# Layer 1's expert stage of an attention, mixer and MoE kernel: register loads without an assertion and once a step on TensorE, down weights in two loads, more small matmuls, routing tables compared with constants in PSUM

## The chip, the cores and the metric

One core of a Trainium2 chip runs the whole program; the other cores are idle. The metric is the device time of one execution in microseconds (us). The engines are TensorE (PE, its weight loads PEld), VectorE (DVE), ScalarE (ACT), GpSimd (POOL) and SyncE (SP, which here only issues transfers). Each has a sequencer of its own that takes its instructions in order; the sequencer's own instructions (register operations, waits) are listed in the profile with a q behind the engine's name (PEldq, DVEq).

## The reference, cut to what matters

Four sequences of 256 tokens with 256 features go through two layers. Layer 0 is a cross attention (16 heads over a context of 128 features) and a mixture of experts, layer 1 a state-space mixer and a second mixture of experts. This is the second mixture, which the change is mostly about:

```python
router_logits = x @ gate_w.T                      # 1024 tokens, 32 experts
topk_w, topk_idx = jax.lax.top_k(softmax(router_logits), 4)
topk_w = topk_w / (sum(topk_w) + 1e-20)
out = sigmoid(x @ shared_expert_gate_w.T) * shared_ffn(x)
for each expert e:
    gate, up = split(x @ gate_up_proj[e].T, 96)
    out = out + comb[:, e] * ((silu(gate) * up) @ down_proj[e].T)
```

Layer 0's mixture has 64 experts, the best four of each token, 64 hidden features, at most 64 tokens to an expert, and a shared part as well. All values are float32.

## The kernel before, in words

The program is one block for each engine, written out by hand, with semaphores between them. The attention of layer 0 runs beside the scans of layer 1's mixer; then come layer 0's experts, the mixer's gate, and layer 1's experts.

**Layer 1's routing.** After the norm, TensorE makes the logits (`route`, L861) and goes on with the shared expert (`shared`, L888, and `shared_out`, L909). Meanwhile VectorE (`feed_forward`, L1586) finds the four best experts of each token, counts the tokens of each expert, and gives each of the 4,096 pairs of token and choice a slot (`place`, L1649). Slots lie in spans of 64 (`BLOCK`), each span belonging to one expert; there are 96 spans. `slots_ready` counts to 1 for the first choices and to 2 for the rest. From then on GpSimd writes the rows of `xn` to their slots in DRAM with 32 indirect transfers (L644), each incrementing `scattered`. VectorE next compares `iota_j` with the ends of the experts' spans (L1684, `behind`) and writes into `blk_e` (L1689) which expert each span belongs to. Then it compares `iota_j` and `iota_p` with the slots' parts (L1698 `block_hot`, L1700 `place_hot`), multiplies (L1704, L1707), and TensorE multiplies the two tables (L930, `rows_of_slots`), from which VectorE makes the rows to which each slot's result is to be put (`rows`, L1709; `rows_ready`). Layer 0 runs the same lines with 64 experts and 32 blocks, without `behind`.

**Weights.** SyncE loads all gate and up weights of layer 1 in one transfer (L442) and all down weights in another (L458) that waits for `rows_ready`, since `down1_w` lies over the routing tables in SBUF (`onehot` and `prod` under its first half, `place_hot`, `block_hot` and `block_rows` under its second).

**Layer 1's expert steps.** A step (24 of them) is 256 slots, that is four spans with an expert each. ScalarE loads the tokens of the first eight steps (L1316) once all 32 scatters have landed; SyncE loads those of the others (L451). TensorE (`steps1`, L1043) does in each step s, in this order: `turn(s + 1)` (four transposes of tokens, L945), `gate_up1(s)` (L997), `turn_hidden(s - 1)` (two transposes, L1009), `down1(s - 2)` (L1024). Of the four spans, the even ones take their weights straight out of the table of all weights, at an address computed from the expert's number; the odd ones take a copy that VectorE (`copy_gate_up`, L1783) and ScalarE (`copy_down`, L1301) have made at a fixed place. Every engine that needs the numbers loads them into registers:

```python
def step_experts(engine, s):
    return nc.values_load_multi_w_load_instructions(
        blk_e[0:1, bass.ds(s * STEP_SPANS, STEP_SPANS)], engines=[engine], min_val=0, max_val=E1 - 1)[1]
```

This is line 260: one load of four registers, and for each of the four three register operations and an assertion that it lies between 0 and 31. TensorE does it twice a step, ahead of `gate_up1` and ahead of `down1`; VectorE and ScalarE once. ScalarE further copies the turned tokens, applies SiLU, copies the turned hidden values; VectorE multiplies gate and up (`product`, L1760) and copies the results out of PSUM (`copy_y`, L1773); GpSimd stores them with two indirect transfers a step (`store`, L608). After the last store the results are loaded back and combined (L461, L1813).

**Small matmuls.** `keep_warm` (L682) issues matmuls of 128 by 128 whose result nobody reads. Ahead of layer 1's experts there are 14 of them, directly behind `rows_of_slots` (L1091), into bank 0.

## Time and profile before

| what | us |
| --- | --- |
| median of 3 executions | 693.65 |
| lowest, highest of the three | 692.46, 696.07 |
| the profiled execution, its own time | 694.01 |
| its span in the profile | 692.2 |
| TensorE busy | 546.5 (79%) |
| VectorE busy | 398.7 (58%) |
| ScalarE busy | 356.6 (52%) |
| GpSimd busy | 333.1 (48%) |

Times in the rows below count from the start of the span, and the profiled execution took 1.8 us more than the span. A row of the timeline gives the start, the duration, engine, line, operation, output and inputs, count, and in brackets the idle time of the engine ahead of it with what ended it; this is inferred from semaphores, and "issue" means that the engine waited for nothing that the profile shows. Matmuls are pipelined and their ends are modelled, so the distance from start to start says more than a duration. All ScalarE instructions carry the line of a helper, L1120. The granted clock is 1.00 at TensorE's full 2.4 GHz and 0.50 at 1.2 GHz.

### The profile page before, as it was taken

How to read it: one execution, taken by the hardware profiler on the slowest of the kernel's cores; microseconds unless marked ns; L12 is line 12 of the kernel's file. 1: busy time of each engine (PE TensorE's matmuls, PEld its weight loads, DVE VectorE, ACT ScalarE, POOL GpSimd, SP SyncE). 2: the span in 40 equal slices, each digit the busy share in tenths (PEclk: the TensorE clock that was granted, in tenths of full speed). 3: DMA queues.
4: the chain of work that ended last, by engine and by line, in shares of the span. 5: the costliest groups of instructions: out<-in, count | busy, mean ns of one | idle time of the engine just before them, and what ended most of it. 6: DMA issues, size and time to landing. Idle time of an engine off the chain costs nothing.

```text
span 692.2 us, 10994 instructions
## 1 busy us (share of the span) xinstructions
PE 546.5 (79%) x3336; PEld 397.2 (57%) x3336; DVE 398.7 (58%) x944; ACT 356.6 (52%) x843; POOL 333.1 (48%) x256
## 2 busy tenths in 40 slices
PE   6998999999999999878999581079993487777700
PEld 4965777887788777554488461076473354444400
DVE  3742256787888799998934232596863033333334
ACT  4756798888998989962214220232320244444301
POOL 1000003776877788844377777210687134444423
PEclk9999999999999999999999986589998599999955
DMA  7778700113113231106427921980127733321063
GB/s 267 262 259 294 260 0 2 62 63 120 61 62 120 61 122 62 62 1 253 173 81 255 385 87 69 315 292 1 39 81 217 244 107 105 98 76 46 30 196 107
DMA packets 53232, 93.38 MB, mean 135 GB/s; under 512 B 5536, under 2 KB 41784, under 8 KB 52928
## 3 DMA queue, kind: packets, MB, share of 16 engines
q1 hardware_dynamic: 44096, 75.05, 31.9%
q0 software_dynamic: 6912, 15.61, 6.9%
q10 hardware_dynamic: 2176, 2.10, 1.0%
q8 instruction: 27, 0.44, 0.3%
q14 instruction: 21, 0.17, 0.1%
HBM read 68.62 MB, written 27.39 MB: 139 GB/s over the span
## 4 chain that ended last, share of the span: by engine, by line


## 5 line engine op out<-in xcount | busy, mean ns | idle before, releaser
L611 POOL DMA_INDIRECT results_dram<-yb,row_put x80 | 79.3, 991 | 85.9 <-DVE yb L1779 45.4
L570 POOL TENSOR_TENSOR y_ssm<-y_ssm,weighted 128x1024 f32<-128x1024 f32 x32 | 75.7, 2369 | 42.8 <-DVE weighted L1482 42.5
L1476 DVE TENSOR_TENSOR_SCAN bank<-bank,drive 128x512 f32<-128x512 f32 x64 | 78.5, 1227 | 2.0 <-POOL drive L551 0.3
L551 POOL TENSOR_TENSOR drive<-du_sb,b_bc 128x1024 f32<-128x1024 f32 x32 | 75.8, 2369 | 2.3 <-DMA c_bc<-bc_dram 2.2
L1120 ACT ACTIVATE probs<-probs,negmax 128x256 f32<-128x256 f32 x128 | 63.3, 501 | 8.0 <-DVE negmax L1455 7.9
L782 PE MATMUL bank<-vo_w,attT 128*128 128x256 f32 x256 | 60.8, 380 | 3.1 <-ACT attT L1120 2.5
L1120 ACT ACTIVATE xbT<-bank 128x512 f32<-128x512 f32 x40 | 23.7, 594 | 75.4 <-PE bank L945 74.5
L830 PE MATMUL bank<-probsT,ctxN_cur 128*128 128x512 f32 x128 | 60.6, 595 | 1.3 <-ACT probsT L1120 1.3
L774 PE MATMUL bank<-ctxT,qT 128*128 128x256 f32 (+1 forms) x256 | 60.8, 380 | 0.0
L768 PE MATMUL bank<-xnT,qk_w 128*128 128x256 f32 (+1 forms) x256 | 60.5, 379 | 0.0
L768 PEld LDWEIGHTS bank<-xnT,qk_w 128*128 128x128 f32 x256 | 48.6, 190 | 19.0 <-issue 13.9
L904 PE MATMUL bank<-xnT,shared_w 128*128 128x512 f32 x128 | 59.2, 621 | 0.0
L1120 ACT ACTIVATE probs<-probs,rowinv 128x256 f32<-128x256 f32 x128 | 54.3, 500 | 0.4 <-DVE rowinv L1463 0.4
L774 PEld LDWEIGHTS bank<-ctxT,qT 128*128 128x128 f32 x256 | 48.4, 190 | 9.2 <-ACT qT L1120 2.3
L1455 DVE CUSTOM_DVE_ANT_0 probs<-bank,mask_cur 128x256 f32<-128x256 f32 x128 | 46.6, 420 | 10.8 <-issue 10.8
L782 PEld LDWEIGHTS bank<-vo_w,attT 128*128 128x128 f32 x256 | 46.1, 190 | 9.1 <-ACT attT L1120 3.3
L686 PE MATMUL bank<-ident 128*128 128x128 f32 x176 | 24.6, 307 | 30.4 <-DMA xb<-results_dram 28.3
L1120 ACT ACTIVATE probsT<-bank 128x512 f32<-128x512 f32 x64 | 34.7, 594 | 26.7 <-PE bank L817 26.4
L997 PE MATMUL bank<-ew,xbT 128*64 x192 | 38.4, 346 | 11.9 <-DVE hshT L1787 7.4
L644 POOL DMA_INDIRECT slots_dram<-xn,slot_i x32 | 39.7, 1241 | 14.3 <-issue 9.5
L1779 DVE COPY yb<-bank 128x512 f32<-128x512 f32 x40 | 27.5, 688 | 32.5 <-DMA results_dram<-yb,row_put 28.1
L1482 DVE TENSOR_TENSOR weighted<-bank,c_bc 128x512 f32<-128x512 f32 x64 | 44.3, 692 | 3.0
(187 smaller groups left out, 1088.3 us busy)
## 6 DMA issues: line engine op xcount, KB each, us to landing
ew<-in_experts_w SPq DMA_DIRECT2D x16, 768.0 KB, 8.6
b_bc<-bc_dram SPq DMA_DIRECT2D x16, 512.0 KB, 3.7
c_bc<-bc_dram SPq DMA_DIRECT2D x16, 512.0 KB, 4.8
slots_dram<-zeros SPq DMA_DIRECT2D x3, 2048.0 KB, 16.1
ew<-in_experts_gu SPq DMA_DIRECT2D x1, 6144.0 KB, 25.5
fold_w<-in_fold_w SPq DMA_DIRECT2D x8, 640.0 KB, 6.4
results_dram<-zeros SPq DMA_DIRECT2D x2, 2048.0 KB, 16.3
hshT<-results_dram SPq DMA_DIRECT2D x8, 512.0 KB, 5.5
```

The lines of the kernel that those rows point to most:

```text
L551: nc.gpsimd.tensor_tensor(drive[:, c, :], du_sb[:, c, :], b_bc[:, BC_BUF[j], :], ALU.mult).then_inc(drive_set, 1)
L570: nc.gpsimd.tensor_tensor(y_ssm[:, c, :], y_ssm[:, c, :], weighted[:, c, :], ALU.add).then_inc(y_added, 1)
L611: nc.gpsimd.indirect_dma_start(out=moe.results, out_offset=bass.IndirectOffsetOnAxis(ap=row_put[:, 2 * s + u:2 * s + u + 1], axis=0), in_= ...
L768: ins = mm(bank[into][:, j * SEQ:(j + 1) * SEQ], qk_w[:, hp, j, c, :], xnT[:, c, bass.ds(b * SEQ, SEQ)], start=(c == 0), stop=(c == DC - 1))
L774: ins = mm(bank[1 + j // 2][:, j % 2 * SEQ:(j % 2 + 1) * SEQ], qT[:, hp % 2, j * P:(j + 1) * P], ctxT[:, bass.ds(b * SEQ, SEQ)], start=Tru ...
L782: ins = mm(bank[6][:, a * D:(a + 1) * D], attT[:, hp % 2, (2 * j + a) * P:(2 * j + a + 1) * P], vo_w[:, hp, j, :], start=(hp == 0 and j == ...
L830: ins = mm(bank[TURNED_BANK][:], ctxN_cur[:, s, :], probsT[:, hp % 2, s, :], start=(s == 0), stop=(s == 1))
L904: ins = mm(bank[first + h][:], shared_w[:, w * 1024 + c * SHARED + j * P: w * 1024 + c * SHARED + (j + 1) * P], xnT[:, c, h * 512:(h + 1) ...
L1120: return nc.scalar.activation(out_, in_, func, **kw)
L1455: ins = v.tensor_tensor_reduce(out=probs[:, hp % 2, j, :], in0=bank[1 + j // 2][:, j % 2 * SEQ:(j % 2 + 1) * SEQ], in1=mask_cur[:, 0:SEQ], ...
L1476: v.tensor_tensor_scan(bank[STATE_BANK][:], bank[DECAY_BANK[h]][:], drive[:, c, r], 0.0, ALU.mult, ALU.add).then_inc(scan_done, 1)
L1482: v.tensor_tensor(weighted[:, c, r], bank[STATE_BANK][:], c_bc[:, BC_BUF[j], r], ALU.mult).then_inc(product_set, 1)
```

## The change

It has five parts.

1. **Register loads.** The assertion and its register operations are left out on all three engines. TensorE loads once a step, from a new table `pair_e` whose four entries for step s are the even spans' experts of step s and those of step s - 2; `down1(s - 2)` uses the last two. The last two `down1` have a load each. VectorE writes `pair_e` with a memset and two copies more.
2. **Down weights** come in two transfers of 16 experts each: the first waits for `slots_ready` alone, the second for `rows_ready` as before. Both are awaited where the one was.
3. **Small matmuls.** The 14 behind `rows_of_slots` become 24 that wait for the first 28 scatters and for the shared part's additions, and 24 more that wait for the last four scatters (a semaphore of their own), all into bank 7.
4. **Constants in PSUM.** ScalarE copies `iota_p` and `iota_j` into bank 0 in both layers, after the norm's copies; in layer 0 it first waits for the last scan's product, whose bank that is. The comparisons L1684, L1698 and L1700 read them there.
5. VectorE waits for the tables (`table_set`) ahead of those comparisons.

```diff
-        "layer 1's tokens": 14}
+        "layer 1's last scatters": 24, "layer 1's tokens": 24}
+LATE_SCATTERS = 4
+TABLE_BANK = 0
...
+        pair_e = sb("pair_e", [1, SPANS + 2 * STEP_SPANS], I32)
...
-        def step_experts(engine, s):
+        def four_experts(engine, table, s):
 
             return nc.values_load_multi_w_load_instructions(
-                blk_e[0:1, bass.ds(s * STEP_SPANS, STEP_SPANS)], engines=[engine], min_val=0, max_val=E1 - 1)[1]
+                table[0:1, bass.ds(s * STEP_SPANS, STEP_SPANS)], engines=[engine], min_val=0, max_val=E1 - 1,
+                skip_runtime_bounds_check_because="the table is clamped to the experts where it is written")[1]
...
             def load_down1():
+                half = E1 // 2
+
+                def load(part):
+                    sp.dma_start(down1_w[0:H1, part * half * D:(part + 1) * half * D].rearrange("p (e d) -> p e d", d=D),
+                                 t["experts1_d"][part * half:(part + 1) * half].rearrange("e p d -> p e d")
+                                 ).then_inc(down1_loaded, 16)
+
+                sp.wait_ge(moe1.slots_ready, 2)
+                load(0)
                 sp.wait_ge(moe1.rows_ready, 1)
-                sp.wait_ge(moe1.slots_ready, 2)
-                sp.dma_start(down1_w[0:H1, 0:E1 * D].rearrange("p (e d) -> p e d", d=D),
-                             t["experts1_d"].rearrange("e p d -> p e d")).then_inc(down1_loaded, 16)
+                load(1)
...
-                            ).then_inc(moe.scattered, 16)
+                            ).then_inc(moe.scattered if c < KT - LATE_SCATTERS else late_scattered, 16)
...
-                def gate_up1(s, k, first):
+                def gate_up1(s, k, first, e):
                     parity = k % 2
-                    e = span_experts(s)
...
-                                     gu1_w[:, bass.ds(e[2 * u], 1), :, c, :].rearrange("p e w f -> p (e w) f"))
+                                     gu1_w[:, bass.ds(e[u], 1), :, c, :].rearrange("p e w f -> p (e w) f"))
...
-                def down1(s, k, first):
+                def down1(s, k, first, e):
                     parity = k % 2
-                    e = span_experts(s)
...
-                            w = odd_down[0:H1, k % 4, u, :] if q else down1_w[0:H1, bass.ds(e[2 * u] * D, D)]
+                            w = odd_down[0:H1, k % 4, u, :] if q else down1_w[0:H1, bass.ds(e[2 + u] * D, D)]
...
-                        gate_up1(s, k, first and k < 2)
+                        e = four_experts(mybir.EngineType.PE, pair_e, s)
+                        gate_up1(s, k, first and k < 2, e)
...
-                    down1(moe.steps - 2, AHEAD - 2, False)
-                    down1(moe.steps - 1, AHEAD - 1, False)
+                    for s in (moe.steps - 2, moe.steps - 1):
+                        down1(s, s % AHEAD, False, four_experts(mybir.EngineType.PE, pair_e, s + 2))
...
                     rows_of_slots(moe)
-                    keep_warm(bank[0], WARM["layer 1's tokens"])
+                    pe.wait_ge(moe.scattered, 16 * (KT - LATE_SCATTERS))
+                    pe.wait_ge(moe.sh_y_added, 4)
+                    keep_warm(bank[7], WARM["layer 1's last scatters"])
+                    pe.wait_ge(late_scattered, 16 * LATE_SCATTERS)
+                    keep_warm(bank[7], WARM["layer 1's tokens"])
                 experts(moe)
...
+                    act.wait_ge(product_set, 4 * STATE)
                 else:
                     norm_std(4)
                     norm_copy(n)
+                run(bank[TABLE_BANK][:, 0:P], iota_p[:], ACT.Copy)
+                run(bank[TABLE_BANK][:, P:P + SPANS], iota_j[:], ACT.Copy).then_inc(table_set, 1)
...
-                    act.wait_ge(moe.scattered, 16 * KT)
+                    act.wait_ge(moe.scattered, 16 * (KT - LATE_SCATTERS))
+                    act.wait_ge(late_scattered, 16 * LATE_SCATTERS)
...
-                    steps.wait(v.tensor_tensor(behind, iota_j[0:1, :].unsqueeze(2).broadcast_to([1, SPANS, E]),
+                    dve.wait_ge(table_set, 2)
+                    steps.wait(v.tensor_tensor(behind, bank[TABLE_BANK][0:1, P:P + SPANS].unsqueeze(2).broadcast_to([1, SPANS, E]),
...
+                    steps.mark(v.memset(pair_e[:], 0))
+                    steps.wait(v.tensor_scalar(blk_e[:, 0:SPANS], blk_ef[:], float(E - 1), None, ALU.min))
+                    even = blk_e[:, 0:SPANS].rearrange("p (s u q) -> p s u q", u=2, q=2)[:, :, :, 0]
+                    pairs = pair_e[:].rearrange("p (s w u) -> p s w u", w=2, u=2)
+                    v.tensor_copy(pairs[:, 0:moe.steps, 0], even).then_inc(moe.blocks_ready, 1)
+                    v.tensor_copy(pairs[:, 2:, 1], even).then_inc(moe.blocks_ready, 1)
...
-                steps.mark(v.tensor_tensor(block_hot[:, :, 0:B], iota_j[:, 0:B].unsqueeze(1).broadcast_to([P, KT, B]),
+                dve.wait_ge(table_set, 1 if moe is moe0 else 2)
+                steps.mark(v.tensor_tensor(block_hot[:, :, 0:B],
+                                           bank[TABLE_BANK][:, P:P + B].unsqueeze(1).broadcast_to([P, KT, B]),
                                            part_f[:, 0, :].unsqueeze(2).broadcast_to([P, KT, B]), ALU.is_equal))
-                v.tensor_tensor(place_hot[:], iota_p[:].unsqueeze(1).broadcast_to([P, KT, P]),
+                v.tensor_tensor(place_hot[:], bank[TABLE_BANK][:, 0:P].unsqueeze(1).broadcast_to([P, KT, P]),
```

## Rows read from the trace of the kernel before

**Rows 1.** Timeline, TensorE, one step of layer 1's experts (start us, us)
```profile
603.33 0.66 PE L945 MATMUL bank<-ident,xb 128*128 128x128 f32 x4
...
604.43 0.37 PE L997 MATMUL bank<-ew,xbT 128*64 x1 [0.44 <-DVE hshT L1787]
...
605.88 0.42 PE L1009 MATMUL bank<-ident,h_tok 128*96 128x128 f32 x2
...
606.74 0.42 PE L1024 MATMUL bank<-down_w,hT 96*64 x1 [0.43 <-ACT hT L1120]
...
607.75 0.66 PE L945 MATMUL bank<-ident,xb 128*128 128x128 f32 x4
```

**Rows 2.** Line 260, 604.6 to 607 us: count, ns min/median/max, first and last start
```profile
L260 PEldq FUSED_REGOPS  x4: 146/148/151, 605.4 to 606.2; - x4
...
L260 PEldq SEQ_ASSERT  x4: 18/18/18, 605.6 to 606.4; - x4
...
L260 PEldq TENSOR_LOAD <-blk_e x1: 333/333/333, 605.0 to 605.0; - x1
```

**Rows 3.** Busy by stretch: PE, PEld, DVE, ACT, POOL, clock, DMA share, GB/s
```profile
600.00:610.00 10.00, 8.08 (x72) 5.28 (x74) 3.38 (x9) 4.14 (x11) 3.93 (x4) 1.00 0.32 97
```

**Rows 4.** Timeline, TensorE, a step of layer 0's experts
```profile
370.38 0.60 PE L945 MATMUL bank<-ident,xb 128*128 128x128 f32 x4
...
370.91 1.15 PE L962 MATMUL bank<-xbT,ew 128*64 128x64 f32 x32
```

**Rows 5.** Timeline, GpSimd, four of layer 1's 32 scatters
```profile
492.97 3.55 POOL L644 DMA_INDIRECT slots_dram<-xn,slot_i  x1 [0.30 <-issue]
...
512.67 4.03 POOL L644 DMA_INDIRECT slots_dram<-xn,slot_i  x1 [0.30 <-issue]
...
517.01 1.36 POOL L644 DMA_INDIRECT slots_dram<-xn,slot_i  x1 [0.30 <-issue]
...
538.03 0.98 POOL L644 DMA_INDIRECT slots_dram<-xn,slot_i  x1 [0.30 <-issue]
```

**Rows 6.** Timeline, VectorE, ahead of and beside those scatters
```profile
487.46 0.42 DVE L1645 TENSOR_TENSOR cum<-bank,first_slot 128x256 f32<-128x256 f32 x1
...
487.92 0.42 DVE L1652 TENSOR_TENSOR prod<-onehot,cum 128x256 f32<-128x256 f32 x1
...
492.31 3.34 DVE L1684 TENSOR_TENSOR xb<-iota_j,blk_end 1x3072 f32<-1x3072 f32 x1
...
511.43 4.42 DVE L1700 TENSOR_TENSOR place_hot<-iota_p,part_f 128x4096 bf16<-128x4096 f32 x1
...
515.76 1.75 DVE L1704 TENSOR_TENSOR block_rows<-block_hot,row_high 128x1536 bf16<-128x1536 bf16 x1
```

**Rows 7.** DMA issues: KB, us to landing; then scatters of 527 to 532
```profile
down_w<-in_experts_d SPq DMA_DIRECT2D x1, 3072.0 KB, 17.7
...
DMA to landing us min/median/max: 6.0/6.6/7.4
```

**Rows 8.** Timeline, VectorE, layer 0's routing
```profile
345.26 0.69 DVE L1678 TENSOR_TENSOR hshT<-sh_silu,sh_up 128x512 f32<-128x512 f32 x1 [0.37 <-ACT sh_silu L1120]
```

**Rows 9.** Timeline, TensorE, small keep-warm matmuls, two records each
```profile
448.31 8.47 PE L686 MATMUL bank<-ident 128*128 128x128 f32 x60 [28.30 <-DMA xb<-results_dram]
...
522.47 3.36 PE L686 MATMUL bank<-ident 128*128 128x128 f32 x28
```

**Rows 10.** Timeline, TensorE: first transposes, gate_up1 of steps 0, 3, down1 of 21
```profile
545.42 1.94 PE L945 MATMUL bank<-ident,xb 128*128 128x128 f32 x8 [19.59 <-DMA xb<-slots_dram]
...
548.22 0.58 PE L997 MATMUL bank<-ew,xbT 128*64 x1 [0.85 <-ACT xbT L1120]
...
559.06 0.37 PE L997 MATMUL bank<-ew,xbT 128*64 x1 [0.37 <-issue]
...
651.78 0.42 PE L1024 MATMUL bank<-down_w,hT 96*64 x1 [0.42 <-ACT hT L1120]
```

**Rows 11.** Busy TensorE, granted clock, DMA share, GB/s, one stretch
```profile
550.00:552.00 2.00, 2.00 (x12) 0.50 1.07 348
```

More of the change, by code:

```diff
@@ L350, in program @@
         gu1_loaded, down1_loaded = sem("gu1_loaded"), sem("down1_loaded")
+        late_scattered = sem("late_scattered")
+        table_set = sem("table_set")
         odd_gu_copied, odd_down_copied = sem("odd_gu_copied"), sem("odd_down_copied")
@@ L978, in down0 @@
                     ins.then_inc(moe.y_done, 1)
-                def span_experts(s):
-                    return step_experts(mybir.EngineType.PE, s)
-                def gate_up1(s, k, first):
+                def gate_up1(s, k, first, e):
                     parity = k % 2
-                    e = span_experts(s)
                     pe.wait_ge(moe.xt_copied, s + 1)
@@ L1053, in steps1 @@
                         if not (first and k < 2):
-                            down1(s - 2, (k - 2) % AHEAD, first and k < 4)
+                            down1(s - 2, (k - 2) % AHEAD, first and k < 4, e)
                 if moe is moe1:
@@ L1059, in experts @@
                     pe.wait_ge(moe.rows_ready, 1)
-                    pe.wait_ge(moe.blocks_ready, 1)
+                    pe.wait_ge(moe.blocks_ready, 2)
                 turn(0, 0, 0, True)
@@ L1063, in experts @@
                     pe.wait_ge(gu1_loaded, 16)
-                    pe.wait_ge(down1_loaded, 16)
+                    pe.wait_ge(down1_loaded, 32)
                 steps = steps0 if moe is moe0 else steps1
@@ L1301, in copy_down @@
                 def copy_down(s, k):
-                    e = step_experts(mybir.EngineType.Activation, s)
+                    e = four_experts(mybir.EngineType.Activation, blk_e, s)
                     if not (isinstance(s, int) and s < 4):
@@ L1327, in feed_forward @@
                     act.wait_ge(moe.sh_y_added, 4)
-                    act.wait_ge(down1_loaded, 16)
-                    act.wait_ge(moe.blocks_ready, 1)
+                    act.wait_ge(down1_loaded, 32)
+                    act.wait_ge(moe.blocks_ready, 2)
                 copy_turned(0, 0)
@@ L1687, in feed_forward @@
                     steps.mark(v.memset(blk_e[:, SPANS:], 0))
-                    steps.settle()
-                    v.tensor_scalar(blk_e[:, 0:SPANS], blk_ef[:], float(E - 1), None, ALU.min).then_inc(moe.blocks_ready, 1)
+                    steps.mark(v.memset(pair_e[:], 0))
[4 more added lines that the diff above has]
+                    v.tensor_copy(pairs[:, 2:, 1], even).then_inc(moe.blocks_ready, 1)
                 if moe is moe1:
@@ L1783, in copy_gate_up @@
                 def copy_gate_up(s, parity):
-                    e = step_experts(mybir.EngineType.DVE, s)
+                    e = four_experts(mybir.EngineType.DVE, blk_e, s)
                     for u in range(2):
@@ L1793, in feed_forward @@
                     dve.wait_ge(gu1_loaded, 16)
-                    dve.wait_ge(moe.blocks_ready, 1)
+                    dve.wait_ge(moe.blocks_ready, 2)
                     for s in range(2):
```

## The prediction

> **What bounds the kernel now.** The page's chain of waits is empty for this kernel, so I followed the end back through the timeline. First the timeline of TensorE in layer 1's experts: a step takes 607.75 - 603.33 = 4.42 us, and its four groups start 1.10, 1.45, 0.86 and 1.01 us apart [rows 1]. The reader is to see two things: behind both short groups of transposes stands a gap of 0.44 us ahead of the next group, and the cause in brackets is wrong there. By the waits in the code `gate_up1` and `down1` need copies made a whole step earlier; what stands between is line 260. Second, the instructions of that line: ahead of `down1` TensorE's sequencer starts the load of four registers at 605.0 and ends the last assertion at 606.4, 1.40 us; 1.0 us of it begins with the first check at 605.4 [rows 2]. There are two such runs a step, 2.8 us of 4.42. I read two facts from this. The load at 605.0 begins before the transposes ahead of it start on the array, at 605.88 [rows 1, 2]: the sequencer runs some 0.9 us ahead, so a load costs only what is longer than that lead. And the sequencer alone fills the step: 2.8 us of loads, the rest issues matmuls and waits. Third, the busy times: TensorE is busy 81% at full clock, ScalarE 41%, GpSimd 39%, VectorE 34% [rows 3]. Nothing else is near its limit.
>
> Ahead of the experts, TensorE stands idle 19.6 us until the first tokens come, at 545.42 [rows 10]. They wait for the 32 scatters of GpSimd, whose last ends at 538.03 + 0.98 = 539.01 [rows 5].
>
> **Register loads.** With one load and no assertion the sequencer needs 4.42 - 1.40 - 1.0 = 2.0 us a step, so the array sets the pace, and I price the step by its groups. Transposes to `gate_up1`: the same pair of groups without a register load between them stands in layer 0, 370.91 - 370.38 = 0.53 us [rows 4]. `gate_up1` to the hidden transposes 1.45, unchanged; `down1` to the next transposes 1.01, unchanged [rows 1]. Hidden transposes to `down1` is shown nowhere without a load: two transposes instead of four, so no less than half of 0.53, 0.27, and no more than the group's whole 0.42 [rows 1]; I take 0.36. Sum 3.35 us (3.26 to 3.41). From `gate_up1` of step 3 to `down1` of step 21 it is 651.78 - 559.06 = 92.72 us now [rows 10], 20 steps of 4.52 and a last piece of 2.31. Then it is 20 x 3.35 + 1.45 + 0.36 = 68.8: **23.9 us saved**. VectorE and ScalarE lose their assertions too; nobody waits for that, since both have a whole step of slack. What is late next is the array itself. GpSimd's two stores a step take 2 x 1.29 = 2.6 us (0.98 of work and 0.30 of issue [rows 5]), below 3.35. Everything behind `down1` of step 21 (stores, loads of results, sums) stays as long as it is.
>
> **The first steps.** `gate_up1` of steps 0 to 3 start 559.06 - 548.22 = 10.84 us apart [rows 10], mostly at half the clock [rows 11]. By the groups above at full clock it is 1.98 + 2.34 + 3.35 = 7.7: 3.2 saved; bounds 1.6 (if the clock is low again) and 3.2. From the first transposes to the first `gate_up1` it is 2.80 us at half the clock [rows 10]; two groups of transposes take half at full clock and the copy between stays, I take 1.4 saved (bounds 0 and 1.4).
>
> **Scatters.** Two of them are stretched where VectorE compares two tensors in SBUF: 3.55 us beside L1684 and 4.03 beside L1700, against 0.98 [rows 5, 6], 5.6 us together. With one operand in PSUM I take this as gone. L1704 keeps both in SBUF; it costs a scatter only 0.38 now (1.36 against 0.98 [rows 5]), because GpSimd came late to it; it can cost up to its 1.75 [rows 6]. L1684 took 3.34 us and cost 2.57, about three quarters of its length; by that L1704 costs 1.3, 0.9 more than now. The short stretch beside L1698, some 0.5, goes as well. I take 5.3 us gained (4.2 to 6.1: L1704 at its full length, and nothing against). The Trainium skill (SBUF — State Buffer, "SBUF: two separate sides") states that the port pair shared by VectorE and GpSimd is locked for the whole instruction and that the loser fully blocks. By that rule the gain would be 4.2 and the forecast 1.1 us later; the trace shows the blocking, but not over the full length. Do the comparisons get slower with a PSUM operand? L1645 reads PSUM and L1652 only SBUF, both 256 elements, both 0.42 us [rows 6]: I take nothing (bounds 0 and 0.1 each, what such short rows could hide). In layer 0 the rows for the tokens are due when ScalarE has done its SiLU, for which VectorE waits 0.37 us [rows 8]; there the change brings 0 (bounds: 0.4 either way). ScalarE's table copies and its new wait, and VectorE's memset and two copies (0.2 us each at most), lie in idle time: ScalarE has only the SiLU of the shared expert queued behind them and waits for TensorE's products there, and VectorE waits for that SiLU. If that cover went they would cost 0.5 us a layer.
>
> **Down weights.** The one transfer takes 17.7 us, beside which scatters take 6.0 to 7.4 us to land [rows 7]. In halves, the first lies under the routing, and the second takes about half as long, some 9 us, and ends about with the last scatter. It is no term of the sum, for the wall of small matmuls ends later than both (below); without that wall the tokens would come a little sooner.
>
> **Small matmuls.** This is where the scatters' gain goes. The last scatter starts at 532.7, the 28th four times 1.29 earlier, 527.6, and lands 6.0 later, 533.6 [rows 7] (bounds 528.6, right after its own 0.98, and 535.0). TensorE has been idle since `rows_of_slots`, 522.5 [rows 9], and I take it as cold, as it was after the idle time ahead of 548 [rows 10, 11]: 30 small matmuls from cold took 8.47 us, 14 at full clock 3.36, 0.24 each [rows 9], so 24 take 8.47 - 6 x 0.24 = 7.0. The last scatters have landed by then, and 24 more take 5.8. The first transposes start at 533.6 + 7.0 + 5.8 = 546.4, against 545.42: **1.0 us lost** (bounds: 4.0 gained; 3.5 lost, if it lands at 535.0 and the clock rises 1.1 us later). The tokens could be there 5.3 us earlier than now and wait. The removed 14 stood in idle time.
>
> **Sum**, against the profiled execution's 694.01 us: - 23.9 - 3.2 - 1.4 + 1.0 = - 27.5, so 666.5 us. The median of the runs shown, 693.65, is 0.4 lower; I leave that in the range.
>
> **The rivals.**
> 1. The load that is left is not covered: the lead of 0.9 us came from the sequencer's own pace and is not there when the array sets it. Then its 0.33 us [rows 2] stands in every step, 3.7 us. Against it: the load begins before the transposes that it follows. 20 x 0.35 = 7 us less, 673.5.
> 2. The wall of small matmuls is longer: the 28th scatter lands late, or the clock stays low through most of the first 24 (0.48 each, 11.5 instead of 7.0). 4.5 us more, 671; with both, 673.
> 3. The step is not set by register loads at all, and another engine's wait takes their place at today's 4.5 us. Only the warm start is left: - 3.2 - 1.4 + 1.0, 690.4. If assertions were not what is long and only the second load went, the sequencer would need 3.0, still below 3.35, so that form gives the forecast. Against it: the busy shares [rows 3] and 2.8 us of line 260.
> 4. Slower: VectorE reads constants in PSUM at a fraction of its pace. The place is layer 0's routing, where 128 x 5,120 elements are compared and every us beyond a slack of 0.4 goes to the tokens, and layer 1's, 8,704 more ahead of `rows_ready`. To eat 27.5 us it takes some 2 ns an element more, three times today's 1.08 (4.42 us for 4,096 [rows 6]); from there on the kernel is slower, at four times by 14 us, 708. Against it: the two rows of 0.42.
>
> **How the numbers follow.** Forecast 0.75, rival 1 0.11, rival 2 0.07, rival 3 0.03, rival 4 0.02, and 0.02 for rival 3 with the longer wall, 695. The forecast's own terms at their good ends give 6.8 us less (1.8 by 3.26 a step, 5.0 by the start) and 660; at their bad ends 7.8 more (1.2 by 3.41 a step, 3.0 by the first steps, 2.5 by the start, 1.1 by L1704) and 674. The range takes in rivals 1 and 2 and a little for groups that pack closer than priced: 658 to 677, which leaves out less than 2 in 10. Faster by over 0.5% (3.5 us), about what a measurement of this kernel can tell from no change, is the forecast with rivals 1 and 2: 0.93. Within 0.5% are rival 3 and half of its form with the wall, 0.04; slower 0.03.
>
> **What would show it.** Steps of 3.3 to 3.4 us between transposes, with TensorE busy over 95%; on its sequencer one load a step, of 0.33 us, and no checks. Scatters of 0.98 beside L1684 and L1700, a stretched one beside L1704, the last ending at 533 to 535. Two blocks of small matmuls ending near 546, the second one after the last scatter has landed, and then full clock from the first step. Steps of 3.7 mean rival 1; steps over 4 with TensorE idle prove the sequencer story wrong; a first transposes' start after 550 is rival 2; L1700 above 5 us is rival 4's start.

## The result, and the profile after

The changed kernel takes 667.34 us in the median of four executions (663.97 to 670.54), against 694.73 for the kernel before (692.46 to 696.07): a ratio of 0.9608, 95% interval 0.9548 to 0.9668. The forecast was 666.5, with a range of 658 to 677. The profiled execution took 670.54 us with a span of 668.7; it is the longest of the four, and its rows are below. Lines have moved: the transposes L945 are now L958, `gate_up1` L997 is L1005, `turn_hidden` L1017, `down1` L1031, the scatters L657, the small matmuls L699, the token loads L1332, the register loads L263, and the comparisons L1684, L1698, L1700 are L1702, L1721, L1724 (L1704 is L1728).

First the timeline of TensorE in layer 1's experts, one step, which answers to [rows 1].

```profile
619.72 0.66 PE L958 MATMUL bank<-ident,xb 128*128 128x128 f32 x4
620.31 0.38 PE L1005 MATMUL bank<-ew,xbT 128*64 x1
...
621.76 0.42 PE L1017 MATMUL bank<-ident,h_tok 128*96 128x128 f32 x2
622.11 0.43 PE L1031 MATMUL bank<-down_w,hT 96*64 x1
...
623.13 0.66 PE L958 MATMUL bank<-ident,xb 128*128 128x128 f32 x4
```

The step is 3.41 us, its groups 0.59, 1.45, 0.35 and 1.02 us apart. The two gaps behind the groups of transposes are gone. The instructions of the register line in the same step, answering to [rows 2], and the busy times, answering to [rows 3]:

```profile
L263 PEldq TENSOR_LOAD <-pair_e x1: 328/328/328, 621.0 to 621.0; - x1
L263 ACTq TENSOR_LOAD <-blk_e x1: 308/308/308, 622.2 to 622.2; - x1
```

```profile
600.00:610.00 10.00, 10.00 (x90) 6.28 (x90) 4.54 (x13) 6.08 (x15) 5.80 (x6) 1.00 0.18 62
```

One load of 0.33 us, no assertion, and a TensorE that is busy 10.00 of 10.00 us at the full clock. The load at 621.0 is for the `gate_up1` that follows the transposes of 623.13: the sequencer now runs more than 2 us ahead. From `gate_up1` of step 3 (559.03) to `down1` of step 21 (628.19) it is 69.16 us instead of 92.72.

The start of the experts, answering to [rows 9, 10], and TensorE's clock in that time (stretch, PE, PEld, DVE, ACT, POOL, clock, DMA share, GB/s), answering to [rows 11]:

```profile
536.23 13.83 PE L699 MATMUL bank<-ident 128*128 128x128 f32 x96 [11.71 <-DMA slots_dram<-xn,slot_i]
549.89 1.04 PE L958 MATMUL bank<-ident,xb 128*128 128x128 f32 x8
551.35 0.37 PE L1005 MATMUL bank<-ew,xbT 128*64 x1 [0.42 <-ACT xbT L1132]
```

```profile
540.00:542.00 2.00, 2.00 (x12) 2.00 (x11) 0.00 (x0) 0.00 (x0) 0.00 (x0) 0.50 0.89 271
542.00:544.00 2.00, 2.00 (x19) 2.00 (x19) 0.00 (x0) 0.00 (x0) 0.00 (x0) 0.94 0.95 272
544.00:546.00 2.00, 2.00 (x21) 2.00 (x20) 0.00 (x0) 0.00 (x0) 0.00 (x0) 1.00 0.88 305
```

The 48 small matmuls (96 records) stand directly ahead of the experts. They begin at half the clock, which rises at about 542.2, 6.0 us after their start (0.94 from 542 to 544 is 1.76 us of 2 at the full clock). The first `gate_up1` follows the first transposes by 1.46 us (2.80 before), and the first four `gate_up1` take 7.68 us (10.84 before).

The scatters of GpSimd, and what VectorE does beside them, answering to [rows 5, 6]:

```profile
494.85 0.98 POOL L657 DMA_INDIRECT slots_dram<-xn,slot_i  x1 [0.31 <-issue]
...
513.64 0.98 POOL L657 DMA_INDIRECT slots_dram<-xn,slot_i  x1 [0.30 <-issue]
...
518.80 1.45 POOL L657 DMA_INDIRECT slots_dram<-xn,slot_i  x1 [0.31 <-issue]
...
534.88 0.98 POOL L657 DMA_INDIRECT slots_dram<-xn,slot_i  x1 [0.30 <-issue]
```

```profile
494.19 3.34 DVE L1702 TENSOR_TENSOR xb<-bank,blk_end 1x3072 f32<-1x3072 f32 x1
...
513.31 4.41 DVE L1724 TENSOR_TENSOR place_hot<-bank,part_f 128x4096 bf16<-128x4096 f32 x1
517.64 1.75 DVE L1728 TENSOR_TENSOR block_rows<-block_hot,row_high 128x1536 bf16<-128x1536 bf16 x1
```

The comparisons have `bank` among their inputs, keep their lengths to 0.01 us, and the scatters beside them take 0.98 us. L1728 reads two tensors in SBUF, and the scatter beside it takes 1.45. The last scatter ends 44.13 us after the first one starts, 49.17 before. The second half of the down weights, issued at 525.99, answering to [rows 7]:

```profile
down_w<-in_experts_d SPq DMA_DIRECT2D x1, 1536.0 KB, 10.0
```

**How runs are compared from here on.** The first scatter starts anywhere from 487.6 to 493.2 us in the fourteen profiles, whatever the kernel. TensorE's granted clock differs from execution to execution: the profile in which the first scatter is latest (e10_nowall_down_late, 493.16) has the lowest mean clock, 0.904, and the one with the highest, 0.927 (e6_w14_0), has it at 487.85. The spread is more than several of the effects sought, so the segments below count from the start of the first scatter, and the medians stand beside them. What follows `down1`(21) takes 40.4 us before, 40.5 after and 39.1 to 41.9 in the others, with no cause traced; the totals hold that too. Each ratio is to the kernel before, run again beside each group of experiments.

| kernel | last scatter ends | token loads issued | first transposes | gate_up1, steps 0 to 3 | gate_up1(3) to down1(21) | median |
| --- | --- | --- | --- | --- | --- | --- |
| before | 49.17 | 52.64 | 55.58 | 10.84 | 92.72 | 694.7 |
| after | 44.13 | 45.65 | 58.16 | 7.68 | 69.16 | 667.3 |
| e1_checks | 44.64 | 46.95 | 57.15 | 8.19 | 69.16 | 668.5 |
| e2_two_loads | 44.77 | 47.62 | 57.27 | 7.69 | 69.15 | 668.9 |
| e3_both | 44.01 | 45.66 | 56.55 | 9.09 | 92.44 | 693.3 |
| e4_sbuf | 48.65 | 50.17 | 57.65 | 7.68 | 69.16 | 669.8 |
| e8_down_late | 44.77 | 50.46 | 57.72 | 7.68 | 69.16 | 668.8 |
| e5_w24_0 | 44.13 | 45.65 | 50.97 | 7.68 | 69.16 | 662.2 |
| e6_w14_0 | 44.12 | 45.65 | 49.31 | 7.69 | 69.15 | 659.5 |
| e12_w10_0 | 44.14 | 45.65 | 48.59 | 7.69 | 69.16 | 657.1 |
| e7_w0_0 | 44.76 | 46.29 | 49.23 | 8.21 | 69.16 | 658.8 |
| e9_nowall_sbuf | 49.30 | 50.81 | 53.66 | 8.32 | 69.16 | 666.6 |
| e10_nowall_down_late | 44.76 | 50.41 | 53.40 | 9.42 | 69.15 | 664.9 |
| e11_nowall_both | 49.71 | 54.02 | 57.06 | 9.69 | 69.16 | 668.2 |

### The profile page after: what moved, and what is told of

Same layout as the page of the kernel before. It is cut to its first block, busy times and chain, and to the rows that moved or that the text cites. A ratio compares the mean times of both kernels' runs of the same rounds, so it can differ in the third digit from the quotient of the medians.

```text
span 668.7 us, 10335 instructions
## 1 busy us (share of the span) xinstructions
PE 556.3 (83%) x3404; PEld 411.1 (61%) x3404; DVE 398.2 (60%) x947; ACT 358.2 (54%) x847; POOL 324.5 (49%) x256
## 4 chain that ended last, share of the span: by engine, by line
## 5 line engine op out<-in xcount | busy, mean ns | idle before, releaser
L699 PE MATMUL bank<-ident 128*128 128x128 f32 x244 | 35.6, 318 | 41.6 <-DMA xb<-results_dram 27.7
L1132 ACT ACTIVATE xbT<-bank 128x512 f32<-128x512 f32 x40 | 23.6, 595 | 85.7 <-PE bank L958 85.7
L795 PE MATMUL bank<-vo_w,attT 128*128 128x256 f32 x256 | 62.5, 388 | 1.2 <-ACT attT L1132 0.7
L699 PEld LDWEIGHTS bank<-ident 128*128 128x128 f32 x244 | 34.9, 233 | 42.1 <-DMA xb<-results_dram 28.1
L1803 DVE COPY yb<-bank 128x512 f32<-128x512 f32 x40 | 27.4, 686 | 32.2 <-DMA results_dram<-yb,row_put 30.9
L1794 DVE TENSOR_TENSOR h_tok<-h_silu,bank 128x192 f32<-128x192 f32 x24 | 8.5, 354 | 59.9 <-ACT h_silu L1132 59.9
```

Of the source, the lines that this page charges most:

```text
L699: mm(free_bank[:, 0:P], ident[:], ident[:], start=True, stop=True)
L795: ins = mm(bank[6][:, a * D:(a + 1) * D], attT[:, hp % 2, (2 * j + a) * P:(2 * j + a + 1) * P], vo_w[:, hp, j, :], start=(hp == 0 and j == ...
L1132: return nc.scalar.activation(out_, in_, func, **kw)
```

## Experiments on the register work

**Assertions back, one load a step.**

```diff
-                table[0:1, bass.ds(s * STEP_SPANS, STEP_SPANS)], engines=[engine], min_val=0, max_val=E1 - 1,
-                skip_runtime_bounds_check_because="the table is clamped to the experts where it is written")[1]
+                table[0:1, bass.ds(s * STEP_SPANS, STEP_SPANS)], engines=[engine], min_val=0, max_val=E1 - 1)[1]
```

> The changed kernel with the assertions put back on all three engines; TensorE still loads once a step. Theory (the array sets the pace, the sequencer only has to stay ahead of it): one run of load and checks was 1.40 us of sequencer time before the change, and before the change the sequencer filled the whole step of 4.42 us with two of them. With one it needs 4.42 - 1.40 = 3.02 us, less than the array's 3.41. So the step stays at 3.41 us, gate_up1(3) to down1(21) stays at about 69.2 us, and the total is that of the changed kernel, 667 +- 2. Then it is the second load with its checks that cost the time, and the assertions cost nothing by themselves. Rival (every register operation longer than the sequencer's lead of about 0.9 us shows on the array, since the lead is not won back within a step): 1.40 - 0.9 = 0.5 us a step, a step of 3.9 us, 79 instead of 69.2 us, total 678 to 680.

Measured: 668.51 us (667.10 to 672.42), ratio to before 0.9607 (0.9567 to 0.9647), the changed kernel's own. The register line over about two steps of TensorE, then the transposes' timeline:

```profile
L263 PEldq FUSED_REGOPS  x8: 146/148/156, 601.5 to 605.6; - x8
L263 PEldq SEQ_ASSERT  x8: 18/18/18, 601.7 to 605.8; - x8
...
L263 PEldq TENSOR_LOAD <-pair_e x2: 333/333/333, 601.0 to 604.3; - x2
```

```profile
602.96 0.66 PE L957 MATMUL bank<-ident,xb 128*128 128x128 f32 x4
606.37 0.66 PE L957 MATMUL bank<-ident,xb 128*128 128x128 f32 x4
```

All of it is there once a step, and the step is still 3.41 us. Only the first steps are 0.5 us longer (8.19 against 7.68 for `gate_up1` of steps 0 to 3), which would fit a lead that has yet to build up; nothing here tests that. The theory holds; the rival (0.5 us in every step) does not.

**Two loads a step, no assertions.**

```diff
-                            down1(s - 2, (k - 2) % AHEAD, first and k < 4, e)
+                            down1(s - 2, (k - 2) % AHEAD, first and k < 4, four_experts(mybir.EngineType.PE, pair_e, s))
```

> The changed kernel, without assertions, but TensorE loads the four registers twice a step again (a second load of the same entries ahead of down1). Theory: the sequencer needs 2.0 + 0.4 = 2.4 us of the array's 3.41, so nothing changes: step 3.41, gate_up1(3) to down1(21) 69.2 us, total 667 +- 2. Rival (a load is exposed where only a short group of transposes stands ahead of it, two instead of four ahead of down1): the load's 0.33 us shows in every step, 3.75 us, 76 instead of 69.2, total about 674.

Measured: 668.85 us (667.70 to 670.32), ratio 0.9613 (0.9574 to 0.9652), steps of 3.40 us. Its transposes and its register line over about two steps:

```profile
602.34 0.66 PE L958 MATMUL bank<-ident,xb 128*128 128x128 f32 x4
605.74 0.66 PE L958 MATMUL bank<-ident,xb 128*128 128x128 f32 x4
```

```profile
L263 PEldq TENSOR_LOAD <-pair_e x5: 328/331/333, 600.8 to 607.3; - x5
```

A load behind only two transposes shows nowhere either. The difference of 1.5 us from the changed kernel's median is within the spread of both, and the segments of the experts' steps show none of it.

**Both edits together.**

> The changed kernel with the assertions back and with two loads a step on TensorE, so the register work of the kernel before in the otherwise changed kernel. Theory (whichever of sequencer and array is slower sets the step): the step is back at 4.4 to 4.5 us, gate_up1(3) to down1(21) at 92 to 93 us, gate_up1(0) to gate_up1(3) at some 10 us, total 691 to 693. With e1 and e2 both at the changed kernel's time this is not additive: 0 + 0 gives 24. Rival (costs add): the excess of this kernel is the sum of the excesses of the other two. Second rival (something else of the change shortened the step, such as the constants or the small matmuls): the step stays below 4 us.

Measured: 693.30 us (690.73 to 695.89, ten executions), ratio 0.998 (0.9949 to 1.0011). The timeline of the transposes, and the register line in about one and a half steps:

```profile
604.42 0.66 PE L957 MATMUL bank<-ident,xb 128*128 128x128 f32 x4
608.89 0.65 PE L957 MATMUL bank<-ident,xb 128*128 128x128 f32 x4
```

```profile
L263 PEldq FUSED_REGOPS  x13: 146/151/151, 599.9 to 606.7; - x13
L263 PEldq SEQ_ASSERT  x12: 18/18/18, 600.1 to 606.6; - x12
...
L263 PEldq TENSOR_LOAD <-pair_e x3: 330/336/352, 601.5 to 606.0; - x3
```

A step takes 4.47 us again, and `gate_up1`(3) to `down1`(21) 92.44. Two edits that each cost nothing in that segment cost 23.3 us together. That is what a maximum of two paths looks like: by subtraction, an estimate from [rows 1, 2], the sequencer needs about 3.0 us of the array's 3.41 with one run of checks, and 4.4 with two. It also settles that the other four parts of the change bring little together: this kernel has them all, and its ratio to before cannot be told from 1. They need not be small each, as the experiments below show. The median is 0.3 us above what the theory allowed.

## Experiments on the start of the experts

**Comparisons from SBUF again**, with the small matmuls in place.

```diff
-                    steps.wait(v.tensor_tensor(behind, bank[TABLE_BANK][0:1, P:P + SPANS].unsqueeze(2).broadcast_to([1, SPANS, E]),
+                    steps.wait(v.tensor_tensor(behind, iota_j[0:1, :].unsqueeze(2).broadcast_to([1, SPANS, E]),
...
-                                           bank[TABLE_BANK][:, P:P + B].unsqueeze(1).broadcast_to([P, KT, B]),
+                                           iota_j[:, 0:B].unsqueeze(1).broadcast_to([P, KT, B]),
...
-                v.tensor_tensor(place_hot[:], bank[TABLE_BANK][:, 0:P].unsqueeze(1).broadcast_to([P, KT, P]),
+                v.tensor_tensor(place_hot[:], iota_p[:].unsqueeze(1).broadcast_to([P, KT, P]),
```

> The changed kernel with the three comparisons reading their constants in SBUF again; ScalarE's copies to PSUM stay. Theory (an instruction of VectorE that reads two tensors in SBUF holds GpSimd up at its own SBUF access; with one operand in PSUM it does not): the scatters beside L1702 and L1724 take 3.5 and 4.0 us again instead of 0.98, GpSimd's 32 scatters are some 5 us longer in sum, the last one ends near 541 instead of 535.9, and the small matmuls and all behind them start some 5 us later: total 672 +- 2. VectorE's comparisons keep their lengths, 3.34 and 4.42 us, and layer 0 starts its expert steps within 0.4 us of where it does now. Rival (the stretch comes from elsewhere, such as from what ScalarE does now): scatters stay at 0.98 and the total at 667. Second rival (the start is set by something else than the scatters): the scatters are longer and the total stays at 667.

Measured: 669.82 us (667.90 to 670.76), ratio 0.9632 (0.9590 to 0.9674). Two of its scatters and its small matmuls, in the timeline:

```profile
494.68 3.55 POOL L657 DMA_INDIRECT slots_dram<-xn,slot_i  x1 [0.30 <-issue]
...
513.72 4.03 POOL L657 DMA_INDIRECT slots_dram<-xn,slot_i  x1 [0.30 <-issue]
```

```profile
536.53 12.83 PE L699 MATMUL bank<-ident 128*128 128x128 f32 x96 [12.84 <-DMA slots_dram<-xn,slot_i]
```

The stretches are back to the hundredth (3.55 and 4.03, as in [rows 5]), so the PSUM operand is what took them away. But the experts did not start 5 us later, and the total is just below the theory's 670 to 674; the first transposes even came 0.5 us earlier, the small matmuls taking 12.8 us instead of 13.8. The second rival was right for the start: the small matmuls began 44.98 us after the first scatter, against 44.50. Why the 28th scatter did not land later although GpSimd reached it 4.5 us later is the next experiment's subject.

**Both halves of the down weights after `rows_ready`.**

```diff
-                load(0)
                 sp.wait_ge(moe1.rows_ready, 1)
+                load(0)
                 load(1)
```

> The changed kernel with both halves of the down weights issued after rows_ready, so the same 3,072 KB at the same place as in the kernel before. Theory (the wall of small matmuls ends later than both): the transfer takes 17 to 18 us from about 526 and ends at about 544, beside it scatters land 6 to 8 us after issue, and the total stays at 667 +- 1.5, as the wall ends at 549.9. Rival (the 28th scatter lands later beside the longer transfer, or the tokens' loads do): the small matmuls start 1 to 2 us later and the total is 669.

Measured: 668.75 us (666.55 to 672.26), ratio 0.9650 (0.9607 to 0.9694). The last scatter ended 44.77 us after the first, but the token loads were issued at 50.46 instead of 45.65. The view of the scatters' line, time from issue to landing of the last one, here and then in the changed kernel:

```profile
L657 POOL DMA_INDIRECT slots_dram<-xn,slot_i x1: 984/984/984, 533.4 to 533.4; - x1
...
DMA to landing us min/median/max: 6.6/6.6/6.6
```

```profile
L657 POOL DMA_INDIRECT slots_dram<-xn,slot_i x1: 983/983/983, 534.9 to 534.9; - x1
...
DMA to landing us min/median/max: 2.4/2.4/2.4
```

The last scatter lands 2.4 us after its start in the changed kernel, where the transfer of the down weights ends 1.1 us after that start, and 6.6 in this one, where the transfer runs on. That isn't all that counts: in e1 and e2 the last scatter, started within 0.2 us of the transfer's end, landed after 3.2 and 3.8 us, and their token loads came at 46.95 and 47.62; the cause of that stays open. In the changed kernel the second half runs from 526.0 for 10.0 us, until 536.0: the 28th scatter, started at 529.72, is held up by it, and the small matmuls start at 536.23, 6.5 us later. In the kernel with SBUF comparisons that half ran from 525.2 for 10.1 us, the 28th scatter started at 534.06 and landed 2.5 us later, at 536.5, so the start stayed. So the late transfer is hidden by the small matmuls: they began 0.6 us later (45.13 against 44.50 after the first scatter), but the first transposes did not come later (57.72 against 58.16). The total, 668.75, is 0.25 above the theory's range and as near to the rival's 669, so it is the segments that decide.

**Fewer small matmuls.** Counts behind the 28th and behind the last scatter: 24 and 0, then 14 and 0, then none.

```diff
-        "layer 1's last scatters": 24, "layer 1's tokens": 24}
+        "layer 1's last scatters": 24, "layer 1's tokens": 0}
```

> The changed kernel without the second block of 24 small matmuls; the first block stays. The changed kernel's blocks run from 536.2 to about 549.9 us; the clock is 0.50 until 542.1 and the second block takes 24 x 0.24 = 5.8 us at full clock, while the tokens of the first step land at about 542. Theory (the wall of small matmuls is what the experts wait for): the first transposes start 5.8 us earlier, near 544, the clock is already up, and the total is 5.8 lower: 661.5 +- 2. Rival (the tokens or the first weight copies are late, and the wall only fills a wait): the start moves by less than 2 us and the total stays above 665.

> The changed kernel with 14 small matmuls behind the first 28 scatters and none behind the last four. Cold ones take 0.48 us, so 14 take 5.9 to 6.7 us and the block ends at about 542.5, about when the tokens land and about when the clock rises. Theory: the first transposes start some 7 us earlier than in the changed kernel, at full clock or within 1 us of it, total 660 +- 2. Rival (transfers beside the first steps, or a clock that falls back, take the gain): the first steps are longer, gate_up1(0) to gate_up1(3) above 9 us instead of 7.7, and the total is no better than with the 24 of the run before, 661 to 664.

> The changed kernel without any small matmul ahead of layer 1's experts. Theory: the first transposes start when the tokens are there, about 542, but TensorE is cold: gate_up1(0) to gate_up1(3) as before the change, partly at half the clock, 10 instead of 7.7 us, and the way from transposes to gate_up1 2.8 instead of 1.46. So 7.8 - 2.3 - 1.3 = 4.2 us less than the changed kernel, total 663, above that of the run with 14. Rival (the small matmuls bring nothing, since the tokens' copies on ScalarE set the first steps): total 660, the same as with 14. Second rival (without them the clock stays low for much of the experts' stage): total above 670.

Measured: 662.24 us (0.9535, 0.9508 to 0.9563), 659.46 (0.9510, 0.9479 to 0.9541) and 658.78 (0.9497, 0.9459 to 0.9535). The theory of the wall holds: the first transposes came 7.2, 8.9 and 8.9 us earlier. The first of the three gained 1.4 more than the second block's 5.8: 0.35 because its first block began sooner (44.15 against 44.50), the rest because the clock rose sooner in it. The last one's 658.78 is nearer its first rival's 660 than the theory's 663. The rival's reason, that ScalarE's copies set the first steps, is not shown by that: part of those steps ran at half the clock and was longer. What the small matmuls are worth was overrated: without any, I had expected 10 us for the first four `gate_up1` and 2.8 to the first; it was 8.21 and 2.05. The timeline and the clock of that kernel:

```profile
537.03 1.94 PE L958 MATMUL bank<-ident,xb 128*128 128x128 f32 x8 [17.10 <-DMA xb<-slots_dram]
```

```profile
538.00:540.00 2.00, 1.90 (x11) 1.34 (x11) 0.00 (x0) 1.57 (x3) 0.00 (x0) 0.50 0.93 285
540.00:542.00 2.00, 2.00 (x20) 1.39 (x20) 0.35 (x1) 1.42 (x3) 0.00 (x0) 0.95 1.06 361
```

The experts' own work brings the clock up some 3.2 us after its start (0.95 from 540 to 542), and those 3.2 us at half speed cost 0.5 + 0.6 = 1.1 us in the two segments. The 48 small matmuls take 13.7 us to save that.

This kernel also shows what L1728 can cost a scatter, with VectorE's row first and GpSimd's behind it:

```profile
513.05 1.75 DVE L1728 TENSOR_TENSOR block_rows<-block_hot,row_high 128x1536 bf16<-128x1536 bf16 x1
```

```profile
513.36 2.30 POOL L657 DMA_INDIRECT slots_dram<-xn,slot_i  x1 [0.30 <-issue]
```

The scatter takes 2.30 us, not the 1.45 of the changed kernel, though neither line was edited: here GpSimd came to it early in L1728. Of the ten kernels with constants in PSUM, five show 2.30 (e1, e2, e7, e8, e10; last scatter ending at 44.64 to 44.77) and five 1.44 or 1.45 (44.01 to 44.14). Which of the two comes does not follow from the edits (e1 and e2 alone show the long one, e3, which has both edits, the short one), and 0.6 us between two rows of the table can be that alone.

**No small matmuls, with the comparisons from SBUF, with the down weights late, and with both.**

> The kernel without small matmuls (the run with none, 658.8 us) and with the three comparisons reading SBUF again. With the wall of small matmuls this edit cost only 2.5 us in total, and the start of the wall did not move, though GpSimd's last scatter ended 4.5 us later; the loads of the tokens were issued 50.2 instead of 45.7 us after the first scatter. Theory (the wall hid it): without the wall the first transposes follow the loads of the tokens, so they move by the whole 4.5 us, from 49.2 to 53.7 us after the first scatter, total 663.3 +- 1.5. Rival (something else holds the start): total within 1 us of 658.8.

> The kernel without small matmuls and with both halves of the down weights issued after rows_ready. With the wall the total stayed, but the loads of the tokens were issued 50.5 instead of 45.7 us after the first scatter, although GpSimd's last scatter ended where it did. Theory (a scatter issued beside the transfer of the down weights lands only about when that transfer does, so a later or longer transfer holds the tokens up; the wall hid it): the first transposes move from 49.2 to about 53.5 to 54 us after the first scatter, total 663.5 +- 1.5. Rival (the landing does not depend on the transfer): total within 1 us of 658.8.

> The kernel without small matmuls, with both of these edits: comparisons from SBUF and down weights late. Theory (the later of two ends counts: scatters end at 48.7 us and land 1.5 us later, or the down weights land at about 52): the loads of the tokens are issued at 52 to 52.6 us after the first scatter, as in the kernel before (52.6), the first transposes start at 55.5 and the total is 665 to 665.5, that is 6.5 above 658.8 and not 4.5 + 4.8 = 9.3. Rival (the two add): 668.

Measured: 666.60 us (0.9594, 0.9557 to 0.9631), 664.89 (0.9565, 0.9525 to 0.9604) and 668.22 (0.9611, 0.9573 to 0.9649). The first transposes moved from 49.23 to 53.66 and 53.40 us after the first scatter: 4.4 and 4.2 us, as both theories had it. Each edit that the small matmuls hid is visible without them. The first total missed its range by 1.8 us: the first scatter of its profile started at 491.41 against 487.80. These 3.6 us lie ahead of layer 1's edited lines, but the edit changes layer 0's comparisons too, and there its share is about 0.5 us (see the last point on the prediction); the rest is the spread described above.

The landing of the last scatter in the kernel with the late down weights:

```profile
L657 POOL DMA_INDIRECT slots_dram<-xn,slot_i x2: 983/984/984, 535.6 to 536.9; - x2
...
DMA to landing us min/median/max: 6.5/6.5/6.6
```

With both edits the transposes moved by 7.8 us, between the 6.3 of the theory and the 8.6 of the rival, and the total is the rival's. One part of it is visible: in that profile VectorE had to wait 1.36 us for a SiLU of the shared expert between its two products, which it had not in the others, so that `rows_ready` and the down weights came 1.7 us later. Without some 1.3 us for that it would be 6.5, an estimate. The same pair of edits with small matmuls is clearer, since the kernel before is that pair: token loads at 45.65 without either, 50.17 with the one, 50.46 with the other, 52.64 with both. So 4.5 and 4.8 give 7.0, not 9.3: two ends of which mostly the later counts. Of the 4.8, 0.6 is the last scatter's later end in e8. How far that holds without the small matmuls stays open.

**Ten small matmuls, for the time that is free anyway.**

> The changed kernel with 10 small matmuls behind the first 28 scatters and none behind the last four. At half the clock they take 4.8 us from 44.5 us after the first scatter and end at 49.3, when the tokens land, so they hide behind the transfer. Theory: first transposes at 49.3, as without small matmuls, and the clock rises earlier than without them, gate_up1(0) to gate_up1(3) 7.7 instead of 8.2: total 0 to 1 us below the run with none, 658 to 659. Rival (they bring nothing): the first steps are as long as without them. The totals alone can hardly tell these apart, the segments can.

Measured: 657.11 us (655.97 to 659.00), ratio 0.9464 (0.9424 to 0.9504), the fastest of all and 1.5% below the changed kernel, whose interval (0.9548 to 0.9668) it doesn't touch.

```profile
531.88 4.24 PE L699 MATMUL bank<-ident 128*128 128x128 f32 x20 [11.48 <-DMA slots_dram<-xn,slot_i]
536.20 1.29 PE L958 MATMUL bank<-ident,xb 128*128 128x128 f32 x8
```

The first token load was issued at 533.26, and the transposes start 2.94 us later, the same distance as in the kernel without small matmuls (534.09 to 537.03) and in the one before: the ten delay nothing. From the first scatter to `gate_up1`(3) it is 58.33 us, against 59.49 with none, 58.71 with 14 and 67.30 in the changed kernel. Of the 1.16 us to the kernel with none, 0.63 is the last scatter's earlier end (44.14 against 44.76), which the small matmuls don't touch; what they bring is 0.5 us in the first steps (7.69 against 8.21). These are segments of one profile each; the totals can't tell none, ten and 14 apart.

## Why the prediction came out right, point by point

**The total** was right to 0.8 us, and the difference of the medians, 27.4 us, is the forecast's 27.5. So close an agreement is luck: the segments, which leave the part ahead of the first scatter out, add up to 25.4 us, and the interval of the ratio allows 23.1 to 31.4. Against the profiled execution (670.54) the forecast was 4.0 us low, and the segments say where: 1.9 ahead of the first scatter, 1.6 at the start, 0.4 in the steps, 0.1 in the end.

**Register loads**, forecast 23.9: measured 23.6. The bound was found rightly in the sequencer, and e1, e2 and e3 show the form of it. Two errors of size partly cancel in it. Transposes to `gate_up1` are 0.59 us apart, not the 0.53 borrowed from layer 0, and the step is 3.405 instead of 3.35, 1.1 us more over twenty. But the last of the twenty has no transposes ahead (`gate_up1` starts at 623.71 and 626.43, 2.72 apart), which twenty equal steps overlooked: 0.7 less. Rivals 1 and 3 are refuted by e2 and by the steps themselves.

**The first steps**, forecast 3.2 and 1.4: measured 3.16 and 1.34. The clock was up before them.

**Scatters**, forecast 5.3: measured 5.04. But my reading of how the stretch is made was wrong. I priced L1704 by "about three quarters of its length", 1.3 us; it cost 0.47 here (and 1.32 in the five kernels in which GpSimd came to it early, where the whole gain was 4.4 to 4.5). The rows that I had give the rule without a fit, namely what is left of VectorE's instruction when GpSimd comes to it. L1684 ran until 495.65 and the scatter began at 492.97: 2.68 left, 2.57 stretched. L1700 ran until 515.85, the scatter began at 512.67: 3.18 left, 3.05 stretched. L1704: 0.50 left, 0.38 stretched. After the change L1728 ran until 519.39, the scatter began at 518.80: 0.59 left, 0.47 stretched. In e7 it was 1.44 left and 1.32 stretched. The same difference, 0.11 to 0.13, each time. The Trainium skill (SBUF — State Buffer, "SBUF: two separate sides") says that of GpSimd and an instruction of VectorE with two inputs in SBUF, whichever starts first holds the shared ports for its whole length, and the other fully blocks. By that rule the traces agree in all five rows; my sentence that it shows the blocking "not over the full length" compared a stretch with the whole instruction instead of with its rest. The bound of 4.2 was added up wrongly as well: 5.6 and 0.5 less 1.37 for L1704's further stretch is 4.75, a forecast 0.5 us later and not 1.1.

**Down weights**, forecast no term: right for this kernel, since the small matmuls end later (e8). The reason was thin, though. "They wait for the 32 scatters, whose last ends at 539.01" leaves out the landing, 542.4 for that last one. Without the small matmuls the late transfer costs 4.2 us (e10), which I had put as "a little". The tokens could have been there 7.0 us sooner (52.64 to 45.65) and not 5.3, and the halved transfer has its part in that.

**Small matmuls**, forecast 1.0 lost: measured 2.6, within the bounds. That is the step that was mis-sized. The 28th scatter landed 0.7 later than priced (0.2 in its start, 0.5 in a landing of 6.5 instead of 6.0), and the block took 13.7 instead of 12.8 us, since its clock stayed at half for 6.0 us. The longer half-speed part alone would have cost 1.7; a small matmul at full clock, priced at 0.24, took 0.22, which gave 0.9 back. The rise comes at no fixed place: 6.0 us after the start here, 2.9 in e5 (a clock of 0.71 from 538 to 540, with the start at 536.30). Rival 2 (4.5 us more) was the right direction at a third of its size.

**Comparisons from PSUM** cost nothing: 3.34, 4.41 and, in layer 0, 4.42 us. Rival 4 is refuted. (Its 708 was short by its own terms: four times 1.08 ns an element on 13,824 elements is 45 us more, 17 beyond the gain and not 14.) In layer 0 I forecast 0 with bounds of 0.4. There VectorE's four table instructions became 2.1 us shorter, yet GpSimd's first fetch of tokens starts 12.42 us after L1698 in both kernels, since a SiLU sets it. The first transposes came 0.5 us earlier (27.13 against 27.63 after L1698 or L1721; 27.62 to 27.64 in the three other kernels with SBUF comparisons, 27.13 or 27.14 in seven others with PSUM, but 25.49 in e7 and e8), a small gain just above the bound, with a cause that I didn't trace.

## What to carry to other kernels

A sequencer that issues registers, checks and matmuls is a path of its own: add up its instructions over one step and compare the sum with the array's time. As long as it is shorter, loads and assertions are free, and one alone may be kept; of the next one, what goes past the array's time is paid in every step (here the second run, 1.40 us of sequencer time, made the step 1.06 longer). When one edit makes something ready earlier, look for the other things that hold the same moment (here the landing of transfers and a wall of small matmuls) before counting the gain, and test edits with the suspected cover taken away. Small matmuls that warm the clock belong only where TensorE waits anyway: ten here or none, not 48. And where two engines block each other, the same line can cost 0.47 or 1.32 us by when they meet, so compare several profiles before crediting an edit with such a difference.

## What the runs showed of the hardware

The blocking between VectorE and GpSimd goes both ways. In layer 0 of the kernel before, VectorE's and GpSimd's timelines show:

```profile
335.07 2.28 DVE L1698 TENSOR_TENSOR block_hot<-iota_j,part_f 128x1024 bf16<-128x1024 f32 x1
337.28 4.41 DVE L1700 TENSOR_TENSOR place_hot<-iota_p,part_f 128x4096 bf16<-128x4096 f32 x1
```

```profile
335.01 1.26 POOL L596 TENSOR_TENSOR hshT<-sh_silu,sh_up 128x512 f32<-128x512 f32 x1 [8.18 <-ACT sh_silu L1120]
338.44 4.38 POOL L596 TENSOR_TENSOR hshT<-sh_silu,sh_up 128x512 f32<-128x512 f32 x1 [2.17 <-ACT sh_silu L1120]
```

GpSimd's product starts 0.06 us before L1698 and runs its usual 1.26 us, and L1698 takes 2.28. Then L1700 is first, and the second product takes 4.38. With one operand in PSUM the same four take 1.23, 4.42, 1.26 and 1.26 us:

```profile
337.00 1.23 DVE L1721 TENSOR_TENSOR block_hot<-bank,part_f 128x1024 bf16<-128x1024 f32 x1
338.14 4.42 DVE L1724 TENSOR_TENSOR place_hot<-bank,part_f 128x4096 bf16<-128x4096 f32 x1
```

And a scatter's landing changes with the bulk transfer beside it: 2.4 us for the last one where the transfer is about to end, 6.5 where it runs on.
